# The down projection of a mixture of experts, one slot further behind the up projection

### What does this kernel compute?

```python
def _L0_xattn_ref(q, k, v, Wq, Wk, Wv):
    qp = relu(einsum('bnd,od->bno', q, Wq)); kp = ...; vp = ...
    E = NORM * einsum('bqhd,bkhd->bhqk', qh, kh)
    return einsum('bhqk,bkhd->bqhd', softmax(E), vh)

def _L0_ffn_ref(x, router_w, up_w, down_w):
    routing_weights = softmax(einsum('bsd,de->bse', x, router_w))
    topk_weights, topk_indices = top_k(routing_weights, 4)
    topk_weights = topk_weights / sum(topk_weights, -1)
    h = gelu(einsum('bsd,edh->bseh', x, up_w))
    expert_outputs = einsum('bseh,ehd->bsed', h, down_w)
    return sum(topk_weights * gathered(expert_outputs, topk_indices))

x = x + _L0_xattn_ref(layernorm(x), ctx, ctx, Wq, Wk, Wv)
x = x + _L0_ffn_ref(layernorm(x), router_w, up_w, down_w)
```

### Which lines change?

`LAG` goes from 3 to 4. On TensorE's queue a slot's down projection is that of the unit four back, the unit whose buffers of h the slot's own unit takes over; the first four slots of a step hold the last four down projections of the group before, and four are left for `drain`. No other engine's instructions or waits change.

```diff
--- before.py
+++ after.py
@@ -60,7 +60,7 @@
     CH = HID // P
     U = E * CH
 
-    LAG = 3
+    LAG = 4
```

### What does the profiler show before the change?

One profiled execution on the slowest core, in us unless ns is written; L12 is line 12 of the kernel. 1 busy time (PEld: TensorE's weight loads), 2 busy tenths in 40 slices (PEclk: granted clock), 3 DMA queues, 4 the chain that ended last, 5 costly groups with the idle time before them and its releaser, 6 DMA issues.

```text
span 1121.5 us, 18616 instructions
## 1 busy us (share of the span) xinstructions
PE 1081.7 (96%) x5995; PEld 903.5 (81%) x5995; DVE 924.4 (82%) x1857; ACT 656.4 (59%) x1063; POOL 680.6 (61%) x558
## 2 busy tenths in 40 slices
PE   5679999999999999999999999999999999999997
PEld 4668878788887878888787888878788887877866
DVE  6567898988889888898988889898888979887757
ACT  2227556565655656565565756556565655656554
POOL 4134584757558475665847566484756748475683
PEclk8889999999999999999999999999999999999999
DMA  8663524435351543526144352524545262441111
GB/s 170 134 80 62 101 53 81 93 66 104 61 110 50 85 89 72 104 54 111 48 89 89 77 104 52 100 58 86 95 76 104 49 99 64 78 81 41 38 48 48
DMA packets 130111, 89.78 MB, mean 80 GB/s; under 512 B 43680, under 2 KB 112160, under 8 KB 130016
## 3 DMA queue, kind: packets, MB, share of 16 engines
q1 hardware_dynamic: 114032, 61.45, 31.3%
q10 hardware_dynamic: 15408, 26.09, 8.8%
q0 software_dynamic: 576, 1.05, 0.6%
HBM read 46.34 MB, written 4.46 MB: 45 GB/s over the span
## 4 chain that ended last, share of the span: by engine, by line
PE 89%; DMA 3%; POOL 2%; issue 2%; DVE 2%; SPq 1%; ACT 1%; ACTq 1%; DVEq 0%; POOLq 0%
PE p_u L961 11%; PE p_y L961 10%; PE p_u L962 10%; PE p_u L963 10%; PE p_y L962 10%; PE p_y L963 10%; PE p_m L1090 9%; PE p_s L1047 5%; PE p_s L1065 5%; PE p_t L967 2%; DMA k_rows<-k_lo 1%; DMA q_rows<-q_hi 1%; PE p_t L963 1%; PE p_t L962 1%; PE p_t L961 1%
## 5 line engine op out<-in xcount | busy, mean ns | idle before, releaser
L638 ACT ACTIVATE h_full<-p_u 128x512 f32<-128x512 f32 x512 | 304.9, 598 | 358.8 <-PE p_u L963 356.3
L545 POOL TENSOR_TENSOR h_lo<-h_full,h_hi 128x512 fp32r<-128x512 f32 x256 | 339.4, 1331 | 254.7 <-DVE h_hi L923 188.8
L792 DVE TENSOR_TENSOR h_lo<-h_full,h_hi 128x512 fp32r<-128x512 f32 x256 | 217.1, 854 | 54.6 <-ACT h_hi L643 46.3
L961 PE MATMUL p_u<-x_hi,up_hi 128*128 128x512 f32 x512 | 215.0, 420 | 0.0
L961 PE MATMUL p_y<-h_hi,dn_hi 128*128 128x512 f32 x512 | 202.5, 396 | 2.2 <-POOL h_lo L545 1.8
L962 PE MATMUL p_y<-h_lo,dn_hi 128*128 128x512 f32 x512 | 202.9, 396 | 0.0
L962 PE MATMUL p_u<-x_lo,up_hi 128*128 128x512 f32 x512 | 202.9, 396 | 0.0
L963 PE MATMUL p_y<-h_hi,dn_lo 128*128 128x512 f32 x512 | 202.5, 395 | 0.0
L963 PE MATMUL p_u<-x_hi,up_lo 128*128 128x512 f32 x512 | 202.1, 395 | 0.0
L643 ACT ACTIVATE h_hi<-p_u 128x512 fp32r<-128x512 f32 x320 | 189.6, 592 | 0.0
L525 POOL TENSOR_TENSOR expert_p<-e_base,logits 128x8 f32<-128x8 f32 x60 | 114.1, 1984 | 59.9 <-DVE logits L855 59.9
(11 more groups left out here) (142 smaller groups left out, 1448.3 us busy)
## 6 DMA issues: line engine op xcount, KB each, us to landing
wb<-w_dram ACTq DMA_DIRECT2D x96, 256.0 KB, 3.8
wb<-w_dram SPq DMA_DIRECT2D x32, 256.0 KB, 3.2
k_rows<-k_hi SPq DMA_DIRECT2D x124, 64.0 KB
k_rows<-k_lo SPq DMA_DIRECT2D x124, 64.0 KB
c_in<-in_ctx_dram SPq DMA_DIRECT2D x16, 256.0 KB, 5.3
q_rows<-q_hi SPq DMA_DIRECT2D x32, 128.0 KB, 4.3
v_rows<-v_sb SPq DMA_DIRECT2D x64, 64.0 KB, 3.6
x_in<-in_x_dram SPq DMA_DIRECT2D x62, 64.0 KB, 3.5
```

The costliest lines, as they stand in the source:

```text
L545: nc.gpsimd.tensor_tensor(h_lo[:, slot % NH, :], h_full[:, slot % NH, :], f32(h_hi[:, slot % NH, :]), ALU.subtract).then_inc(h_lo_pool, 1)
L638: nc.scalar.activation(h_full[:, slot % NH, :], p_u[:, slot % 2, :], ACT.Gelu_apprx_tanh).then_inc(h_full_ready, 1)
L792: nc.vector.tensor_tensor(h_lo[:, slot % NH, :], h_full[:, slot % NH, :], f32(h_hi[:, slot % NH, :]), ALU.subtract).then_inc(h_lo_dve, 1)
L961: nc.tensor.matmul(out, lhs_hi, rhs_hi, start=start, stop=False)
```

### How long did it take before?

| | |
|---|---|
| time, median (lowest to highest) | 1123.74 us (1121.19 to 1124.77) |
| profiled execution, its span | 1123.19 us, 1121.5 us |
| granted TensorE clock, mean | 0.988 |
| TensorE busy (matmuls) | 1081.7 us, 96% |
| VectorE busy | 924.4 us, 82% |
| ScalarE busy | 656.4 us, 59% |
| GpSimd busy | 680.6 us, 61% |
| chain that ended last | PE 89%, DMA 3%, POOL 2%, issue 2%, DVE 2% |

### Did it help?

About level: a run takes 0.24% more time than it did.

The changed kernel takes 1125.60 us, the kernel before 1122.39 (medians of 22 executions each; one of the changed kernel's, at 2711 us, is left out of the comparison that follows). The ratio, formed from all the others, is 1.0024, 95% interval 1.0016 to 1.0032: slower by about 2.7 us. The profiled execution took 1126.14 us, its span is 1124.4 against 1121.5.

A forecast was written before the change was run, and what follows sets the result against it. The prediction took TensorE to bound the kernel where the change acts. Gains of 0.8 us in the steady steps, 1.4 in the last step and 0.3 in the tail gave 2.5 us less, about 1121.3 us, range 1117.5 to 1125.5.

The forecast's parts named there:

- About 0.2 us of new delay for h_hi in a bare slot: ScalarE's write of h_hi, where nothing else stands in the slot, waits for that slot's down projection: about 0.2 us later.
- It is not on the path: h_hi would end at about 603.45 us, before the up projection two slots on begins at 604.31, so its delay costs nothing.
- The wait for w_norm takes most of the gain back, 0.8 us is left: Steady steps: of 2.5 us saved at down projections, much is lost waiting for w_norm, timed by VectorE and GpSimd; 0.8 counted.
- the 0.18 us per step that was counted: Waiting of down projections in the steady stretch that the change can give back: 14 x 0.18 = 2.5 us.
- 1.4 us in the last step and 0.3 in the tail: One slot of slack takes about 1.4 us from down projections' 4.0 us of waits, perhaps 0.3 more where VectorE is late.
- The way to the other side: h_hi's 0.2 us delay passes through VectorE and GpSimd to the scores, twice per step: 6.4 us, time 1127.6; slower 0.12.

### Why was the prediction wrong?

The prediction said 1121.3 us, no change or slightly faster, with a range up to 1125.5; the kernel took 1125.6, slower by 0.24% (0.16 to 0.32%). As a change it said 2.5 us less, and about 2.7 us more were measured.

The main cause: with four buffers and the down projection four units back, the high part of h (`h_hi`) of a unit can only be written after the down projection of the same slot. In slots 24 and 25 VectorE's queue has this h work ahead of the router's logits. The logits come 0.15 us later, and the first of the four powers that GpSimd makes from them (the exponentials of the router's softmax) takes 2.14 us in place of 2.06. The whole path from the logits over the powers to the routing weights (`w_norm`), for whose transpose TensorE already waited in every step, ends 0.23 us later. With 0.04 us ahead of the router's first matmul a step takes 66.07 us in place of 65.80, 4.0 us over the run up to the last routing; 1.1 us come back in the last step. That it comes in by the write of h_hi is shown by the kernel with a fifth buffer of h_hi, which keeps the later down projection: 1120.6 us, 0.25% under the kernel before. That slots 24 and 25 carry a loss is shown twice: delaying these two alone, in the kernel before, cost 0.19% (0.07 to 0.31%), and freeing these two alone, in the changed kernel (with a fifth buffer of h_hi), brought 1113.7 us. The delay of these two alone was 0.11 us per step and not 0.27, as the logits came only 0.09 us later; why less than in the changed kernel was not followed up, nor were the 0.04 us ahead of the router's first matmul varied.

Point by point:

- "About 0.2 us of new delay for h_hi in a bare slot": right. ScalarE's write in slot 26 starts 3.95 us behind the router's first matmul, 3.73 before.
- "It is not on the path": this is the step that failed. The prediction looked only at the up projection two slots on, and found more than 0.8 us of room there. VectorE's queue had none. Its operations start in the order of its program, and in slot 25 the logits stand behind h_hi and h_lo: h_hi came 0.15 us later, and so did the logits.
- "The wait for w_norm takes most of the gain back, 0.8 us is left": wrong in sign. The gain itself was there, and larger than the 0.18 us per step that was counted: the matmuls of the down projections started 0.25 us per step sooner. It was right that VectorE and GpSimd set the time of `w_norm`, but the sum held that time fixed. Where TensorE waits for a result in every step, each delay on the way to that result is paid in full. Counted from the router's first matmul, TensorE came to the transpose 0.23 us sooner (its last matmul ahead of it starts at 15.56 us, not 15.79), as the wait ahead of the down projection was gone, and the transpose started 0.23 us later, so the wait grew by 0.46 us. That the prediction left 0.8 us of the gain was a guess with no row behind it.
- "1.4 us in the last step and 0.3 in the tail": the mechanism was right, the sum of both too large. TensorE's waits ahead of down projections there fell from 4.0 to 1.5 us, and from the last routing to the end 1.1 us were won, not 1.7.
- The way to the other side, by which the delay of h_hi passes over VectorE to the scores, was named with the right delay and the right carrier, but given a small chance (0.12) and put at the wrong place. The weight loads of the scores waited 14.3 us in the changed kernel, 14.2 before; the delay showed at `w_norm`. With the transposes moved one slot later it did show at the scores, and the time stayed (1125.2 us).

Not foreseen at first, and found only when delaying all slots but 24 and 25, in the kernel before, made it 0.43% faster (1116.9 us): the same delay in slot 26 alone made it 0.70% faster (1115.5 us). It puts VectorE's `h_lo` behind GpSimd's first power; the power then takes 1.82 us, not 2.06, GpSimd's next operation, a sum, 1.31 us, not 1.48, and the powers behind it start 0.58 us earlier. TensorE has 0.15 us of this ahead of the transpose of `w_norm` and 0.29 at the scores. In the changed kernel slot 26 is late as well, but so are the logits, and the two starts (h_lo at 4.65, power at 4.71) stay in the old order. With slots 24 and 25 freed the order turns and the step takes 65.37 us; with all slots freed it does not turn, and the step takes 65.74 (both with the fifth buffer). So with the order turned the later down projection goes with a gain of 0.4 us per step, where as it stands it loses 0.27.

### What carries over to other kernels?

Before a wait is moved, follow each engine's queue behind it, not only the first reader of the buffer: the cost lies where something that TensorE already waits for stands behind the delayed operation in the same queue. A ring of n buffers whose reader runs n units behind its writer has its wait in the writer's own slot; either the ring gets one more buffer, or the reader stays at n - 1. And where a tenth of a microsecond can swap two operations of VectorE and GpSimd, read their starts and durations in the trace first: here that order went with 7 us, more than the change was worth.

### What did the runs show of the hardware?

In these traces VectorE's `h_lo` and GpSimd's sum into `acc`, each with two operands in SBUF, lengthen each other. VectorE's `h_lo` mostly takes 0.69 us; begun at 600.57 in the kernel before, 0.62 us into GpSimd's sum (599.95 to 601.43), it took 1.42 and ended at 601.99, 0.56 us behind the end of the sum. The same sum took 1.48 us when it began while an `h_lo` ran, and 1.31 when it began first. The Trainium skill, "SBUF — State Buffer", section "SBUF: two separate sides", says that VectorE, with two inputs from there, and a GpSimd operation that reads there share a pair of ports as an exclusive lock: whichever starts first has it for the whole instruction. For an `h_lo` begun inside the sum the trace agrees roughly (0.56 us is most of one `h_lo` after the sum's end). For a sum begun inside an `h_lo` it agrees in part: that `h_lo` had 0.33 us to go (599.59 to 600.28), and the sum took only 0.17 us more. For the powers, 8 elements wide, it agrees only in part too: an `h_lo` begun 0.08 us behind a power of 1.82 us still took 0.69, so the power did not keep it out for its whole length. But the first power took 2.03 to 2.14 us in the six kernels in which that `h_lo` began first, and 1.82 in the three in which the power did.
